# Attention with the transposes two slots behind the scores and four probability buffers

### What is the reference?

```python
q, k, v = map(to_heads, jnp.split(x @ w_qkv, 3, axis=-1))
sim = jnp.einsum('bhid,bhjd->bhij', q * SCALE, k) + rel * slopes   # first attention
sim = jnp.where(causal, mask_value, sim)
attn = jax.nn.softmax(sim, axis=-1)
out = jnp.einsum('bhij,bhjd->bhid', attn, v)
return out.transpose(0, 2, 1, 3).reshape(b, n, HEADS * DIM_HEAD) @ w_out + b_out
```

### What was edited?

The probabilities get a ring of four buffers instead of two. Transposes come two slots behind the scores, value sums three and outputs four. The division of pair n-1 comes in the slot of n, after the shifts of n. The copy of transposed group 0 goes from VectorE to ScalarE, behind the second exponential, and VectorE's copies of groups 2 and 4 stand after the division. The tile of v is computed one slot ahead instead of two.

```diff
-        prob = sb("prob", [P, 2, 2, CAUSAL])
+        prob = sb("prob", [P, 4, 2, CAUSAL])
...
-            slot(-1, 6, "V")
             slot(-1, 7, "VP")
             slot(0, 0, "SVP")
-            slot(0, 1, "STVP")
-            slot(0, 2, "STVPA")
+            slot(0, 1, "SNVP")
+            slot(0, 2, "SNTVP")
+            slot(0, 3, "SNTVPA")
             with loop(0, B - 1) as b:
-                for k in range(3, PAIRS + 3):
-                    slot(b, k, "STVPAO")
+                for k in range(4, PAIRS + 4):
+                    slot(b, k, "SNTVPAO")
...
 (TensorE, turn)
                     if c == 2:
-                        pe.wait_ge(s_td, 3 * n + 1)
+                        pe.wait_ge(s_ta, 3 * n + 1)
...
 (TensorE, slot)
-                        turn(b, k - 1, 0)
-                        turn(b, k - 1, 1)
+                        turn(b, k - 2, 0)
+                        turn(b, k - 2, 1)
...
-                        output(b, k - 3)
+                        output(b, k - 4)
                     if "A" in work:
-                        sum_values(b, k - 2)
+                        sum_values(b, k - 3)
...
 (ScalarE, slot)
-                        for o in range(3):
-                            exponential(b, k, o)
+                        exponential(b, k, 0)
+                        exponential(b, k, 1)
                     if "T" in work:
-                        turn_copy(b, k - 1, 1)
+                        turn_copy(b, k - 2, 0)
+                    if "S" in work:
+                        exponential(b, k, 2)
+                    if "T" in work:
+                        turn_copy(b, k - 2, 1)
...
 (VectorE, slot)
                     if "S" in work:
-                        for o in range(2):
+                        for o in range(8):
                             shift(b, k, o)
+                    if "N" in work:
+                        invert(b, k - 1)
+                        scale(b, k - 1)
                     if "T" in work:
-                        turn_copy(b, k - 1, 0)
-                    if "S" in work:
-                        for o in range(2, 8):
-                            shift(b, k, o)
-                    if "T" in work:
-                        turn_copy(b, k - 1, 2)
+                        turn_copy(b, k - 2, 2)
                     if "P" in work:
                         q_low(b, k + 1)
-                    if "T" in work:
-                        turn_copy(b, k - 1, 4)
-                    if "P" in work:
                         k_low(b, k + 1)
                     if "O" in work:
-                        add_output(b, k - 3)
-                    if "S" in work:
-                        invert(b, k)
-                        scale(b, k)
+                        add_output(b, k - 4)
+                    if "T" in work:
+                        turn_copy(b, k - 2, 4)
```

More of the change, by code:

```diff
@@ L332, in slots @@
         def slots(slot, loop):
-            slot(-1, 6, "V")
             slot(-1, 7, "VP")
             slot(0, 0, "SVP")
-            slot(0, 1, "STVP")
-            slot(0, 2, "STVPA")
+            slot(0, 1, "SNVP")
+            slot(0, 2, "SNTVP")
+            slot(0, 3, "SNTVPA")
             with loop(0, B - 1) as b:
-                for k in range(3, PAIRS + 3):
-                    slot(b, k, "STVPAO")
-            for k in range(3, PAIRS + 3):
-                slot(B - 1, k, ("S" if k < 8 else "") + ("T" if k < 9 else "") + ("V" if k < 6 else "")
-                     + ("P" if k < 7 else "") + ("A" if k < 10 else "") + "O")
+                for k in range(4, PAIRS + 4):
+                    slot(b, k, "SNTVPAO")
+            for k in range(4, PAIRS + 4):
+                slot(B - 1, k, ("S" if k < 8 else "") + ("N" if k < 9 else "") + ("T" if k < 10 else "")
+                     + ("VP" if k < 7 else "") + ("A" if k < 11 else "") + "O")
         def seq(b, k):
@@ L382, in values @@
                     n = PAIRS * b + k
-                    half, j = (k + 2) // 4 % 2, (k + 2) % 4
+                    half, j = (k + 1) // 4 % 2, (k + 1) % 4
                     if past(n + 1):
                         pe.wait_ge(s_sh, 8 * n + 8)
[L386 to L389, removed]
+                    pe.wait_ge(s_xt[j], 32 * (seq(b, k + 1) + 1))
                     cols, tile = slice(T * half, T * half + T), slice(P * j, P * j + P)
@@ L401, in scores @@
                         for u in range(2):
[L403 to L408, removed]
+                            if i == 0 and u == 0 and past(n - 2):
+                                pe.wait_ge(s_ta, 3 * n - 6)
+                            if i == 0 and u == 1 and past(n - 4):
+                                pe.wait_ge(s_x, n - 4)
+                            if i == 1 and u == 0 and past(n - 3):
+                                pe.wait_ge(s_ac, n - 3)
                             if i == 1 and u == 1:
-                                pe.wait_ge(s_vc, min(n + 2, N_PAIRS) if isinstance(n, int) else n + 2)
+                                pe.wait_ge(s_vc, n + 1)
                             rows = slice(DH * u, DH * u + DH)
@@ L425, in turn @@
                 def turn(b, k, c):
-                    n, ring = PAIRS * b + k, k % 2
+                    n, ring = PAIRS * b + k, k % 4
                     if c == 0:
@@ L430, in turn @@
                     if c == 0 and past(n):
-                        pe.wait_ge(s_td, 3 * n - 1)
+                        pe.wait_ge(s_td, 2 * n - 1)
                     if c == 1 and past(n):
-                        pe.wait_ge(s_td, 3 * n)
+                        pe.wait_ge(s_td, 2 * n)
                     if c == 2:
-                        pe.wait_ge(s_td, 3 * n + 1)
+                        pe.wait_ge(s_ta, 3 * n + 1)
                     if c == 3:
-                        if not isinstance(n, int) or n + 1 < N_PAIRS:
-                            pe.wait_ge(s_sh, 8 * (n + 1) + 4)
+                        if not isinstance(n, int) or n + 2 < N_PAIRS:
+                            pe.wait_ge(s_sh, 8 * (n + 2) + 4)
                         else:
-                            pe.wait_ge(s_ta, 2 * n)
+                            pe.wait_ge(s_ta, 3 * n)
                     if c == 4:
-                        pe.wait_ge(s_ta, 2 * n + 1)
+                        pe.wait_ge(s_ta, 3 * n + 2)
                     for u, j in TURNS[c]:
@@ L451, in sum_values @@
                     n, p, ring = PAIRS * b + k, k % PAIRS, k % 2
-                    pe.wait_ge(s_td, 3 * n + 3)
-                    pe.wait_ge(s_ta, 2 * n + 2)
+                    pe.wait_ge(s_td, 2 * n + 2)
+                    pe.wait_ge(s_ta, 3 * n + 3)
                     pe.wait_ge(s_vc, 8 * b + k // 4 * 4 + 4)
-                    if not isinstance(n, int) or n + 2 < N_PAIRS:
-                        pe.wait_ge(s_sh, 8 * (n + 2) + 7)
+                    if not isinstance(n, int) or n + 3 < N_PAIRS:
+                        pe.wait_ge(s_sh, 8 * (n + 3) + 7)
                     else:
@@ L470, in output @@
                     pe.wait_ge(s_ac, n + 1)
-                    if not isinstance(n, int) or n + 3 < N_PAIRS:
-                        pe.wait_ge(s_sh, 8 * (n + 3) + 6)
+                    if not isinstance(n, int) or n + 4 < N_PAIRS:
+                        pe.wait_ge(s_sh, 8 * (n + 4) + 6)
                     else:
@@ L489, in slot @@
                     if "T" in work:
-                        turn(b, k - 1, 2)
+                        turn(b, k - 2, 2)
                     if "P" in work:
@@ L493, in slot @@
                     if "T" in work:
-                        turn(b, k - 1, 3)
+                        turn(b, k - 2, 3)
                     if "V" in work:
@@ L497, in slot @@
                     if "T" in work:
-                        turn(b, k - 1, 4)
+                        turn(b, k - 2, 4)
                     if "O" in work:
-                        output(b, k - 3)
+                        output(b, k - 4)
                     if "A" in work:
-                        sum_values(b, k - 2)
+                        sum_values(b, k - 3)
                 slots(slot, pe.Fori)
@@ L510, in exponential @@
                     u, i = SHIFTS[o]
-                    tile = prob[:, ring, u, PROB_AT[i]:PROB_AT[i] + P * (i + 1)]
+                    tile = prob[:, k % 4, u, PROB_AT[i]:PROB_AT[i] + P * (i + 1)]
                     act.wait_ge(s_sh, 8 * n + o + 1)
@@ L528, in v_copy @@
                 def v_copy(b, k):
-                    act.wait_ge(s_v, PAIRS * b + k + 3)
-                    nc.scalar.copy(v[:, (k + 2) // 4 % 2, (k + 2) % 4], zs[1][:]).then_inc(s_vc, 1)
+                    act.wait_ge(s_v, PAIRS * b + k + 2)
+                    nc.scalar.copy(v[:, (k + 1) // 4 % 2, (k + 1) % 4], zs[1][:]).then_inc(s_vc, 1)
                 def av_copy(b, k):
@@ L537, in slot @@
                     if "O" in work:
-                        av_copy(b, k - 3)
+                        av_copy(b, k - 4)
```

(16 more changed lines are left out.)

### What does the profiler show before the change?

The page is one execution under the profiler, slowest core; times in us unless marked ns, Lnnn a source line. Parts: engine busy times, 40 slices in busy tenths (PEclk is TensorE's granted clock), DMA queues, the critical chain, the costliest instruction groups (busy, mean ns, idle before and its releaser), DMA issues. The chain is left out here.

```text
span 2153.1 us, 44946 instructions
## 1 busy us (share of the span) xinstructions
PE 1926.7 (89%) x13345; PEld 1496.6 (70%) x13345; DVE 1846.0 (86%) x5311; ACT 1397.0 (65%) x3669; POOL 131.0 (6%) x124
## 2 busy tenths in 40 slices
PE   5989489999999999969988695899999999999689
PEld 4878467777777777747877574677777777777467
DVE  6867679999999999977875796899999999999677
ACT  3556167777777777745562684777777777777477
POOL 0012100000000000000020240000000000000042
PEclk9999789999999999989999797999999999999789
DMA  2002000000000000000010321000000000000033
GB/s 65 1 11 69 26 16 7 11 5 5 10 3 8 10 3 8 1 26 1 1 59 1 98 79 36 9 4 11 8 3 10 5 5 10 5 5 1 1 111 86
DMA packets 69838, 44.89 MB, mean 21 GB/s; under 512 B 9760, under 2 KB 62528, under 8 KB 69696
## 3 DMA queue, kind: packets, MB, share of 16 engines
q1 hardware_dynamic: 69696, 43.39, 7.1%
HBM read 32.80 MB, written 2.10 MB: 16 GB/s over the span
## 5 line engine op out<-in xcount | busy, mean ns | idle before, releaser
L513 ACT ACTIVATE a_prob<-a_prob,a_neg_max 128x512 f32<-128x512 f32 (+3 forms) x1024 | 570.6, 560 | 258.0 <-DVE a_neg_max L572 258.0
L572 DVE CUSTOM_DVE_ANT_0 a_prob<-bank,a_rel 128x512 f32<-128x512 f32 (+3 forms) x1024 | 440.0, 486 | 22.1 <-issue 10.0
L447 PE MATMUL bank<-ident,a_prob 128*128 128x128 f32 x2560 | 372.4, 277 | 14.9 <-DVE a_prob L601 9.9
L447 PEld LDWEIGHTS bank<-ident,a_prob 128*128 128x128 f32 x2560 | 300.6, 141 | 90.4 <-DVE a_pt L579 11.7
L601 DVE TENSOR_SCALAR a_prob<-a_prob,a_inv 128x512 f32<-128x512 f32 (+3 forms) x1024 | 314.8, 381 | 4.5
L464 PE MATMUL bank<-a_pt,a_v 128*64 128x512 f32 (+3 forms) x2048 | 303.9, 439 | 0.0
L579 DVE COPY a_pt<-bank 128x512 f32<-128x512 f32 x384 | 264.5, 689 | 43.2 <-PE bank L447 42.1
L464 PEld LDWEIGHTS bank<-a_pt,a_v 128*64 128x64 f32 x2048 | 135.6, 136 | 153.0 <-issue 119.3
L513 ACT ACTIVATION_READ_ACCUMULATOR a_prob<-a_prob,a_neg_max 128x1 f32 x1024 | 195.6, 191 | 0.0
L412 PE MATMUL bank<-a_k_pair,a_q_pair 64*128 64x128 f32 (+3 forms) x1024 | 180.7, 348 | 8.4 <-DVE a_k_pair L588 4.3
L420 PE MATMUL bank<-a_k_pair,a_q_pair 64*128 64x128 f32 (+3 forms) x1024 | 168.5, 324 | 0.0
(11 more groups left out here) (240 smaller groups left out, 3720.5 us busy)
## 6 DMA issues: line engine op xcount, KB each, us to landing
t_w<-in_L_ffn_w SPq DMA_DIRECT2D x64, 256.0 KB, 3.8
early<-in_L_ffn_w SPq DMA_DIRECT2D x32, 256.0 KB, 3.1
a_xt_seq<-a_xt_hi SPq DMA_DIRECT2D x64, 64.0 KB, 1.8
a_xt_seq<-a_xt_lo SPq DMA_DIRECT2D x64, 64.0 KB, 1.9
x_tokens<-in_L_attn_x SPq DMA_DIRECT2D x4, 512.0 KB, 6.7
out<-x_tokens SPq DMA_DIRECT2D x8, 256.0 KB, 2.4
early<-in_L_attn_w_qkv SPq DMA_DIRECT2D x2, 512.0 KB, 5.3
a_wo<-in_L_attn_w_out SPq DMA_DIRECT2D x2, 512.0 KB, 5.6
```

The costliest lines, as they stand in the source:

```text
L447: ins = pe.transpose(turn_to[c][:, col:col + P], prob[:, ring, u, src:src + P], ident[:])
L513: nc.scalar.activation(tile, tile, ACT.Exp, bias=neg_max[:, ring, o:o + 1], scale=-1.0, accum_out=total[:, ring, o:o + 1]).then_inc(s_e, 1)
L572: nc.vector.tensor_tensor_reduce(out=prob[:, ring, u, at:at + size], in0=score_at(u, i), in1=rel[:, T - size:T], scale=-slope, scalar=-MAS ...
```

### How long did it take before?

| what | value |
|---|---|
| median of three runs | 2156.05 us (2155.32 to 2156.1) |
| the profiled execution: its time, span | 2154.93 us, 2153.1 us |
| busy: TensorE, VectorE, ScalarE | 89%, 86%, 65% of the span |
| granted TensorE clock, mean | 0.956 of full speed |
| one group copy out of PSUM, 128x512 | 689 ns on VectorE, 569 ns on ScalarE |
| exponentials, 1024 in two attentions | 570.6 us busy, mean 560 ns |
| waits of 400 to 900 us: VectorE before a shift, for nothing that the profile shows | 3.8 us in 5 gaps, longest 0.8 us |

### Did it help?

Change in run time: +1.3%.

| what | before | after |
|---|---|---|
| median, runs side by side | 2155.69 us | 2182.11 us (2180.39 to 2186.16) |
| ratio | | 1.0128, 95% interval 1.0110 to 1.0146 |
| the profiled execution's span | 2153.1 us | 2179.7 us |
| busy: TensorE, VectorE, ScalarE | 89%, 86%, 65% | 88%, 80%, 66% |
| first scores to last scores, both attentions together | 1299.1 us | 1325.1 us |

The change costs 26.4 us of the median. In the profiled executions the spans differ by 26.6 us, and 26.0 us of that lie between the first and the last scores of the two attentions.

The account below looks back on a forecast made before the run. The prediction took TensorE (97%) and VectorE (95%) as almost full in attention, with TensorE's 9.8 us a slot as floor. Saving 0.18 us in each of 128 slots, 23 us, plus 5 us of drain gave 18 us less: 2138 us, range 2112 to 2163.

Parts of the forecast that it names:

- TensorE's own work: In an attention slot of 10.22 us: about 9.8 us without the estimated 0.4 us idle, the floor after the change.
- the wait before the tile of v: TensorE's wait for VectorE's eighth shift: that shift would end some 0.9 us earlier and the wait would go.
- the forecast slot: Attention slot after the change: about 10.1 us, with 0.25 us of new wait.
- VectorE gets slack of about 1 us: In attention slots: a copy of 0.69 us leaves VectorE and the division moves behind the shifts, giving about 1 us.
- The slack also hides VectorE's gap at the loop turn: At each loop turn: VectorE's slack of about 1 us would also hide its gap of up to 0.8 us.
- The copy of group 0 ends 4.0 us after the scores start: ScalarE's copy: TensorE comes to transpose group 2 after 3.75 us, so an estimated 0.25 us of new wait.
- the 23 us over 128 slots: Total gain in attention's slots: 0.18 us off each of 128 slots, 23 us.
- Each attention drains: End of each attention: one pipeline stage more to drain, adding 5 us to the kernel.
- The strongest way to the other side: ScalarE delivers group 0 some 0.3 us later, new wait exceeds old, 2175 us; chance of slower overall 0.22.

### Why was the prediction wrong?

**The main cause of the outcome.** The kernel became 26.4 us slower, and 19 of these come from the turn of the loop over sequences, because VectorE's long division no longer stands at the end of the loop's body. At each turn VectorE's sequencer has no instruction for about 2.8 us after the branch, in both kernels. Before, 2.46 us of queued divisions covered most of it; after, one copy of 0.68 us does, the bare gap grows from 0.7 to 1.1 us to 2.4 to 2.7 us, and TensorE's clock drops to 1.2 GHz in 6 of the 12 turns. With the sequences written out instead of looped, the changed kernel took 2144.6 us (from 2182.1) and the old one 2137.5 us (from 2155.6): the branch costs 37.5 us after and 18.1 us before. With the division put last in the slot again the bare gap was at most 1.0 us, the clock didn't drop at the turns, and the jump cost about 0.9 us a turn instead of 3.0. The Trainium skill, page "Runtime: NRT & Kernel Launch", section "Instruction fetch mechanics", says that a taken branch to code outside of the two pages that the sequencer holds has to fetch the target first. The trace agrees with a stall of 2.8 us on VectorE where the branch is taken; where the loop ends, VectorE idles 0.2 us behind it in the changed kernel. That the 2.8 us are such a fetch was not tested: ScalarE and TensorE take the same branch within 0.3 us.

**The gain that did not come.** The ordinary slot (the work of one pair of heads, without a loop turn) went from 10.15 to 10.30 us instead of to about 10.1, as forecast. TensorE waits for ScalarE's copy of transposed group 0, which stands behind two exponentials of 0.7 us each and ends 4.2 us after the scores start; TensorE could go on after 3.8 us. With this copy moved ahead of the second exponential and nothing else, the changed kernel took 2131.0 us, 51 us less, and 25 us less than the kernel before. This one place is worth more than the whole loss.

**Which of the two decided.** The forecast was 18 us less and the result 26 us more. Of these 44 us, 19 are the turn and 25 all else, the ordinary slots above all: with no loop turns the changed kernel is still 7 us slower than the old one, where 18 us less were forecast. So a right reckoning of the turn alone wouldn't have given the right sign, while the early copy made the kernel faster with all of its turns in it.

Point by point:

- *TensorE's own work is about 9.8 us of a slot of 10.22 us, and the wait before the tile of v goes.* Right: with the early copy the slot was 9.82 us, and after the change v follows the transposes without a wait. But 10.22 us is one slot in eight; the others took 10.15 us, so that the forecast slot (9.8 us and 0.25 us of new wait) would have saved only 0.1 us and not 0.18.
- *VectorE gets slack of about 1 us.* Right in ordinary slots, where it waits 1.3 us for scores after the change.
- *The slack also hides VectorE's gap at the loop turn.* This step failed, at 19 us. I read the 0.8 us before the shift as the size of the gap. It was what was left of 2.8 us after 2.46 us of queued divisions, and the change took these away. Slack before the branch helps little, since the branch itself comes behind the last copy and, at the end of a sequence, behind 1.0 us of statistics: in one turn VectorE's sequencer reached it 0.6 us after the next scores had started.
- *The copy of group 0 ends 4.0 us after the scores start and costs a wait of 0.25 us.* Right mechanism, wrong size, and this failed step took away the gain. I took 1.25 us from the scores to the first shift; it is 1.48 us even with an idle VectorE, and the timeline of the kernel before already showed 1.49. With it my own sum gives 4.2 us for the end of the copy, a wait of nearly 0.5 us and a slot of about 10.3 us. That is what was measured: the copy ended after 4.2 us and group 2 started after 4.26 us. The slot lost 0.15 us where I forecast a gain, and the 23 us over 128 slots fall with this.
- *Each attention drains (finishes the pairs under way after its last scores) one stage more, 5 us together.* The drains cost 4 us each, but the scores of each attention start some 3.6 us earlier (275.45 instead of 279.13 us in the first), with one tile of v less ahead of them. Outside of the slots the sum is 0.6 us.
- *The strongest way to the other side was ScalarE's late copy, 2175 us.* This came true: the copy was 0.2 us later than reckoned, against the 0.3 us supposed, and the new wait exceeded the old. It took the forecast gain away, and 7 us of loss are left of it without loop turns. The other 19 us came from the branch, which I did not have among the rivals.

**Would the copy on VectorE have been better?** No. In the new order, with the division ahead of the low halves and of the addition, the copy put back on VectorE gave 2224.5 us. The next scores wait for the addition, and the ring of scores, shifts, division and addition takes 10.6 us. This order needs the move to ScalarE; the depth with another order of VectorE and the copy there was not tried. And putting the division back to the end of the new slot is no cure for the turn: that took 2195.1 us, because the low halves of q and k then wait 0.9 us a slot for ScalarE's casts.

**What stays open.** With no loop turns the changed kernel is still 7 us behind the old one. Slot by slot, the traces of the two give some 16 us more for the ordinary slots and 2 us for the last ones; the 14 slots at the end of a sequence (10.30 instead of 10.76 us) give 6 us back and the first slots of each attention another 6. I did not separate them by a run, and the early copy was not tried together with the sequences written out. The change also moves ScalarE's copy of k ahead of the sixth exponential and its copy of group 3 ahead of the last two; what that does was not tested. Why the clock drops in some turns and not in others stays open too.

### What carries over to other kernels?

Look at what each engine has queued when it reaches a loop's branch: long operations without waits at the end of the body cover the time until the next instruction comes, and an idle time there is what is left of it, not its size. When a wait is removed, work out for the engine that takes over the job at which time it delivers, from measured starts of a slot, not from busy shares; here one place in ScalarE's order was worth 51 us at 74% busy. A deeper pipeline doesn't remove rings through a shared bank: list what the next scores wait for, and keep long work out of the way from the first shift to there.

### What did the runs show of the hardware that was not expected?

- The branch of the same loop costs VectorE about 2.8 us before and after the change (639.4 to 642.2, 653.1 to 655.9 us; 2.7 to 3.1 us over all turns), ScalarE and TensorE at most 0.3 us. In the trace of the changed kernel one round has 407 records of VectorE, 283 of ScalarE and 1,368 of TensorE with its weight loads, so the engine with the most records isn't the one that stalls.
- The branch is passed while divisions still run. The Trainium skill, page "Advanced Engine Details and Errata", section "Engine Queue Depths", gives VectorE a queue of 8; the trace agrees as far as it shows: the branch came 0.1 us after the first of eight divisions had started.
- In 6 of the 12 turns of the changed kernel TensorE's clock fell from 2.4 to 1.2 GHz for 3.4 us, and these turns took about 1.4 us longer than the others. The length of the idle times doesn't tell which: around a fall TensorE idled 1.33 and 0.97 us (the turn at 737 us) or 1.49 and 0.98 us (566 us), and 1.60 and 0.98 us (823 us) or 1.48 and 0.97 us (482 us) passed without one.
- From the start of the scores to the first shift pass 1.48 us even where VectorE idles, although the last score matmul that it needs starts after 0.90 us. The rows don't split the 0.58 us from there.
